# Cross-attention with a routed feed-forward: projecting the context instead of x, taking gate logits out of the score product, and another order around the first expert ranks

## The chip, the cores and the metric

The kernel runs on one core of one Trainium2 chip. The metric is the device time of one execution in microseconds (us). The engines of the core have names that the profile uses: PE (TensorE) multiplies matrices, DVE (VectorE) and ACT (ScalarE) work element by element, POOL (GpSimd) does small set-up work and scatters rows by indirect transfers, SP (SyncE) issues most transfers. PEld is PE's loading of the stationary operand. Each engine works through its own program in order, and waits on semaphores for the others.

## The reference

The input is x (32 sequences of 64 tokens, 128 features) and a context of the same shape. All numbers are 32-bit floats.

```python
# attention, causal, within each sequence of 64
xn = layernorm(x)
q, k, v = xn @ w_q, ctx @ w_k, ctx @ w_v
s = (q @ k.T) / sqrt(128);  s = where(causal, s, -inf)
x = x + softmax(s) @ v
# feed-forward: one shared expert and the best 2 of 8 experts, hidden size 512
xn = layernorm(x)
shared = silu(xn @ shared_w1.T) @ shared_w2.T
logits = xn @ gate_w.T
top_k_gates, top_k_idx = top_k(logits, 2);  gates = softmax(top_k_gates)
x = x + shared + sum over the 2 chosen experts e of gate_e * (silu(xn @ w1[e].T) @ w2[e].T)
```

## The kernel before

The 2048 tokens are 16 tiles of 128 tokens (two sequences each), four quads of 4 tiles, two groups of 8 tiles. With numbers counted from 0, group 0 holds quads 0 and 1.

**Loads.** SP issues, in one queue: the first weights; then for each group x of its two quads (512 KB each, once by features and once by tokens; semaphore `ld_x`), the remaining small weights after the first of them, and then the context of its two quads (256 KB each, `ld_cT`); then the shared expert's weights and all experts' weights.

**Attention.** The mean and the scale of the first layer norm are left out of the products: `w_q` is centred, and a row's scale `rstd1` multiplies the scores afterwards. PE folds both weights into one matrix `qk_w`, and `project_t(q)` multiplies x of a quad by it (`tT`, copied out of PSUM by ACT in `evacuate_t`). `score(g)` writes a causal mask into one PSUM bank and adds 16 products of 64x64, with `tT` as the stationary operand and the context moving. DVE's `softmax(g)` takes the maximum, subtracts it and multiplies by `rstd1`, which POOL makes by a power (`inverse_root`) from the variances of DVE's `statistics1(q)`. ACT takes the exponential, PE transposes the probabilities, and `attend(g)` multiplies them by the projected values in thirds of 3, 3 and 2 tiles. `residual(g)` on DVE divides by the row sum and adds x.

**Gate logits.** They are made before the second layer norm is known. The centred gate matrix `gw_c` (8 columns) is folded into the value projection, so that `attend` yields the attention's part of the logits. The part of x comes from `gate_x(q)`: 4 products of PE with a tile of x as the stationary operand and 8 columns moving. `logits_of(g)` adds the two.

**Routing.** `choose(g)` on DVE finds the best two experts of each token in a group (`chosen`). PE counts with `rank(g)` how many tokens ahead chose the same expert; DVE's `assign(g)` makes row numbers of that, and POOL sends 32 tiles of rows to a buffer in device memory that is sorted by expert, 16 for each group. After both groups `plan_blocks`, `number_slots`, `choose_slots`, `tabulate` and `read_tables` (DVE and PE in turn) build a table of 39 blocks of up to 128 rows of one expert. SP reads from the table which block of rows to load into `xg`.

**Feed-forward.** The second layer norm's result of a tile is written to `sent` by ACT (`normalise`; tiles 4 to 7 by POOL), transposed by PE (`transpose_x2n`, line 608) and copied by ACT to `x2nT`. The shared expert of a quad is `up(n)`: four chunks of 512 columns into two PSUM banks in turn (line 659), each followed by a Silu on ACT (`hidden`), and `down(n)`: 16 products for each quad's 4 tiles (line 672). Then come the 39 blocks: `turn_rows` (line 739) transposes 128 rows, `block_up` (line 745) and `block_down` (line 757) are four products each. After the last block PE does the shared expert for the last quad (`up`, `last_down`), while the scattered results are read back and added.

**What sets the order.** Each engine's order is the order of the calls in its own program, written out by hand. PE's stands at lines 694 to 732, then the blocks from 762 on; ACT's at 835 to 875; DVE's at 1103 to 1139. Every `pe.wait_ge` at the head of a step holds up all steps behind it on PE, and the same holds for the others. A few of PE's lines around the first ranks, for the sake of the names:

```python
attend(1)
transpose_x2n(0, 0)
rank(0)
up(0, 0, 2)
transpose_x2n(0, 1)
```

## Time and profile before

| | us |
|---|---|
| median of 3 runs (141.24 to 142.04) | 141.28 |
| the profiled execution | 141.44 |
| its span, from the first to the last instruction | 139.6 |

| engine | busy us | share of the span |
|---|---|---|
| PE | 132.1 | 95% |
| DVE | 87.7 | 63% |
| POOL | 84.7 | 61% |
| ACT | 52.9 | 38% |

Times in the profile count from the start of the span. Busy shares are averages over stages with different limits: an engine can be busy with work that nobody needs next. What sets the end is read from the chain of work that ended last: it is followed back from the last instruction, at each step to whatever released it. A row of a timeline gives the start, the time taken by the merged instructions, the engine, line and operation, what it writes and reads, and in square brackets how long the engine stood idle before it and who ended that. Matmuls are pipelined, so the next row of PE can start before the one above it has ended. A 32-bit product counts as two instructions.

### The profile page before, as it was taken

How to read it: one execution, taken by the hardware profiler on the slowest of the kernel's cores; microseconds unless marked ns; L12 is line 12 of the kernel's file. 1: busy time of each engine (PE TensorE's matmuls, PEld its weight loads, DVE VectorE, ACT ScalarE, POOL GpSimd, SP SyncE). 2: the span in 40 equal slices, each digit the busy share in tenths (PEclk: the TensorE clock that was granted, in tenths of full speed). 3: DMA queues.
4: the chain of work that ended last, by engine and by line, in shares of the span. 5: the costliest groups of instructions: out<-in, count | busy, mean ns of one | idle time of the engine just before them, and what ended most of it. 6: DMA issues, size and time to landing. Idle time of an engine off the chain costs nothing.

```text
span 139.6 us, 4279 instructions
## 1 busy us (share of the span) xinstructions
PE 132.1 (95%) x1083; PEld 117.9 (84%) x1084; DVE 87.7 (63%) x405; ACT 52.9 (38%) x97; POOL 84.7 (61%) x117
## 2 busy tenths in 40 slices
PE   5899999899998979999999999999999999999991
PEld 5676999643996459999999999999999999999490
DVE  6459789899888746455355544455655455552872
ACT  3133856886217820422333223333223333223420
POOL 5732504857778567877855777778777544555600
DMA  4999995001112325433332232323322222259552
GB/s 115 337 386 435 433 437 214 5 0 61 47 50 90 106 76 144 99 100 79 97 97 58 76 96 81 92 76 95 95 71 82 61 76 76 55 130 338 162 226 75
DMA packets 12909, 18.94 MB, mean 136 GB/s; under 512 B 2387, under 2 KB 9046, under 8 KB 12640
## 3 DMA queue, kind: packets, MB, share of 16 engines
q1 hardware_dynamic: 9904, 14.19, 31.0%
q0 software_dynamic: 2272, 4.27, 9.0%
q10 hardware_dynamic: 720, 0.34, 0.9%
q8 instruction: 5, 0.08, 0.2%
q14 instruction: 8, 0.07, 0.2%
HBM read 12.86 MB, written 6.38 MB: 138 GB/s over the span
## 4 chain that ended last, share of the span: by engine, by line
PE 84%; DVE 6%; DMA 4%; ACT 2%; SPq 1%; issue 1%; DVEq 0%
PE wide_ps L757 26%; PE bank L745 25%; PE bank L659 10%; PE wide_ps L672 8%; DMA acts_sb<-acts 4%; PE bank L739 3%; PE bank L683 2%; PE bank L520 2%; DVE x L941 2%; PE bank L570 2%; PE wide_ps L534 1%; DVE stat L910 1%; PE bank L608 1%; ACT x2nT L826 1%; ACT h_sb L833 1%
## 5 line engine op out<-in xcount | busy, mean ns | idle before, releaser
L495 POOL DMA_INDIRECT picked<-y_sb,goes_to x39 | 38.7, 993 | 19.5 <-DVE y_sb L1155 10.2
L879 ACT ACTIVATE hT<-bank 128x512 f32<-128x512 f32 x39 | 23.3, 597 | 54.6 <-PE bank L745 54.6
L757 PE MATMUL wide_ps<-w_sb,hT 128*128 x312 | 41.7, 277 | 0.0
L745 PE MATMUL bank<-xgT,w_blk 128*128 128x128 f32 x312 | 41.3, 275 | 0.0
L470 POOL DMA_INDIRECT routed<-sent,place x32 | 31.8, 994 | 11.8 <-issue 10.3
L757 PEld LDWEIGHTS wide_ps<-w_sb,hT 128*128 128x128 f32 x312 | 37.9, 192 | 0.5 <-issue 0.2
L745 PEld LDWEIGHTS bank<-xgT,w_blk 128*128 128x128 f32 x312 | 38.1, 192 | 0.1
L1155 DVE TENSOR_SCALAR y_sb<-wide_ps,row_gate 128x128 f32 (+1 forms) x39 | 13.7, 351 | 35.4 <-PE wide_ps L757 33.9
L1147 DVE COPY w_blk<-w_sb 128x512 f32 x39 | 17.1, 438 | 0.0
L659 PE MATMUL bank<-x2nT,w_sb 128*128 128x512 f32 x32 | 15.4, 610 | 1.0 <-ACT x2nT L826 0.7
L1146 DVE COPY xgT<-bank 128x128 f32<-128x128 f32 x39 | 11.0, 281 | 3.3 <-PE bank L739 3.3
L672 PEld LDWEIGHTS wide_ps<-w_sb,h_sb 128*128 128x128 f32 x96 | 11.1, 192 | 2.0 <-issue 2.0
L672 PE MATMUL wide_ps<-w_sb,h_sb 128*128 128x128 f32 x96 | 11.4, 276 | 0.7 <-ACT h_sb L833 0.7
L833 ACT ACTIVATE h_sb<-bank 128x512 f32<-128x512 f32 x16 | 9.4, 594 | 5.7 <-PE bank L659 5.7
L659 PEld LDWEIGHTS bank<-x2nT,w_sb 128*128 128x128 f32 x32 | 5.2, 189 | 7.6 <-ACT h_sb L833 4.3
L739 PE MATMUL bank<-ident,xg 128*128 128x128 f32 x39 | 10.8, 277 | 0.0
L442 POOL TENSOR_SCALAR var_eps<-mv 128x8 f32<-128x8 f32 (+1 forms) x4 | 1.0, 254 | 11.4 <-DVE mv L913 11.3
L820 ACT ACTIVATE sent<-x,shift,rstd 128x128 f32<-128x128 f32 x12 | 4.9, 480 | 5.4 <-DVE shift L957 5.4
L1149 DVE COPY row_gate<-xg 128x1 f32 (+1 forms) x39 | 5.7, 145 | 0.0
L443 POOL TENSOR_TENSOR rstd<-var_eps,minus_half 128x8 f32<-128x8 f32 (+1 forms) x4 | 5.4, 1359 | 0.3
L739 PEld LDWEIGHTS bank<-ident,xg 128*128 128x128 f32 x39 | 5.6, 143 | 0.1
L1150 DVE COPY goes_to<-xg 128x1 uint32 (+1 forms) x39 | 5.6, 143 | 0.0
(161 smaller groups left out, 139.6 us busy)
## 6 DMA issues: line engine op xcount, KB each, us to landing
w_sb<-w_cols SPq DMA_DIRECT2D x2, 2048.0 KB, 14.7
xg<-routed SPq DMA_DIRECT2D x39, 66.0 KB
acts_sb<-acts SPq DMA_DIRECT2D x4, 512.0 KB, 6.3
acts_sb<-acts SPq DMA_DIRECT2D x4, 256.0 KB, 6.8
acts_sb<-picked SPq DMA_DIRECT2D x2, 512.0 KB, 4.8
acts_sb<-picked SPq DMA_DIRECT2D x4, 256.0 KB, 3.7
picked<-y_sb,goes_to POOLq DMA_INDIRECT x39, 2.3
w_sb<-w_cols SPq DMA_DIRECT2D x2, 256.0 KB, 7.4
```

Source lines behind the costliest of these rows:

```text
L470: G.indirect_dma_start(routed, bass.IndirectOffsetOnAxis(place[:, i, k:k + 1].bitcast(U32), 0), sent[:, i, k, :], None).then_inc(sent_part ...
L495: G.indirect_dma_start(picked, bass.IndirectOffsetOnAxis(goes_to[:, b:b + 1], 0), y_sb[:, b, :], None, bounds_check=2 * T - 1, oob_is_err= ...
L659: mm(ps_up[m % 2][:], w1_sb[:, NE, c * P:(c + 1) * P], x2nT[:, q * QW:(q + 1) * QW], start=True, stop=True).then_inc(h_psum, 1)
L672: last = mm(ps_y[n][:, i * D:(i + 1) * D], h_sb[:, n % 2, c, i * P:(i + 1) * P], w2_sb[:, NE, c, :], start=(c == 0), stop=(c == HC - 1))
L739: nc.tensor.transpose(ps_xg[:, 0:P], xg[:, u, 0:D], ident[:]).then_inc(xg_psum, 1)
L745: last = mm(ps_hT[u][:, c * P:(c + 1) * P], w1_blk[:, u, c * P:(c + 1) * P], xgT[:, u, :], start=True, stop=True)
L757: last = mm(ps_yb[u][:, 0:D], hT[:, u, c * P:(c + 1) * P], w2_sb[:, bass.ds(e, 1), c, :].rearrange("p a d -> p (a d)"), start=(c == 0), st ...
L833: A(h_sb[:, n % 2, c, :], ps_up[(n * HC + c) % 2][:], ACT.Silu).then_inc(h_sbuf, 1)
L879: A(hT[:, u, :], ps_hT[u][:], ACT.Silu).then_inc(hT_done, 1)
L1146: V.tensor_copy(xgT[:, u, :], ps_xg[:, 0:P]).then_inc(xgT_done, 1)
L1147: V.tensor_copy(w1_blk[:, u, :], w1_sb[:, bass.ds(e, 1), :].rearrange("p a h -> p (a h)"))
L1155: V.tensor_scalar(y_sb[:, bass.ds(b, 1), :].rearrange("p a d -> p (a d)"), ps_yb[u][:, 0:D], gate, None, ALU.mult).then_inc(yb_ready, 1)
```

## The change

1. **The context is projected.** `project_k(q)` multiplies the context of a quad by the folded weights (transposed now) into `keys`; x itself is the stationary operand of the score product. SP issues the context of a group before its x.
2. **Gate logits out of the score product.** Each chunk of 64 keys gets 8 more columns, which hold `gw_c` (one copy by ACT for all 32 chunks). The score product then has 72 columns, and the last 8 are x times the gate matrix. DVE copies them to `x_gate` inside `softmax`. `gate_x` is gone. A group's scores now take two banks (`pair`), which both groups share: `score(1)` waits until DVE has read group 0 (`s_read`).
3. **Order at the start.** Value projections move: the first stands ahead of the first scores, the others are spread. On DVE `know_candidates` goes to the front, and `softmax(0)` ahead of the statistics of quads 2 and 3. POOL makes the two constants that `know_candidates` needs earlier.
4. **Order around the ranks and the third quad.** PE does the first chunk of `up(0)` before `rank(0)`. Products of the second quad's last tile stand between the transposes of the third quad; the last quad's transposes move behind the third quad's chunks, and ACT's `normalise` and `hidden` are interleaved. DVE adds the first quad's shared result before it reads the tables.

The diff, cut to its core (`...` marks what is left out):

```diff
                 quads = range(g * QG, (g + 1) * QG)
                 for q in quads:
-                    sp.dma_start(acts_sb[:, q, 0:2, :], acts[q, :, 0:2, :]).then_inc(ld_x[q], 16)
+                    sp.dma_start(acts_sb[:, q, 2, :], acts[q, :, 2, :]).then_inc(ld_cT[q], 16)
                     if q == 0:
                         sp.dma_start(w_sb[:, W_EARLY:W_ALL], w_small[:, W_EARLY:W_ALL]).then_inc(ld_w2, 16)
                 for q in quads:
-                    sp.dma_start(acts_sb[:, q, 2, :], acts[q, :, 2, :]).then_inc(ld_cT[q], 16)
+                    sp.dma_start(acts_sb[:, q, 0:2, :], acts[q, :, 0:2, :]).then_inc(ld_x[q], 16)
...
-            def project_t(q):
-
-                pe.wait_ge(ld_x[q], 16)
+            mm(ps_small[:, 0:D], wk_sb, wq_c[:], start=True, stop=True).then_inc(qkw_psum, 1)
+
+            def project_k(q):
+
+                pe.wait_ge(ld_cT[q], 16)
                 if q == 0:
                     pe.wait_ge(qkw_done, 1)
                 if q >= 2:
-                    pe.wait_ge(t_sbuf, q - 1)
-                mm(ps_t[q % 2][:], qk_w[:], x_cols_of(q), start=True, stop=True).then_inc(t_psum, 1)
+                    pe.wait_ge(keys_sbuf, q - 1)
+                mm(ps_t[q % 2][:], qk_w[:], c_cols(q * QW, QW), start=True, stop=True).then_inc(keys_psum, 1)
...
-                    pe.wait_ge(s_read, j + 1)
+                    pe.wait_ge(s_read, GROUPS)
...
-            def gate_x(q):
-
-                pe.wait_ge(ld_x[q], 16)
-                if q == 0:
-                    pe.wait_ge(gw_done, 1)
-                for i in range(q * QT, (q + 1) * QT):
-                    last = mm(ps_route[:, i * NE:(i + 1) * NE], acts_sb[:, q, 0, (i % QT) * P:(i % QT + 1) * P],
-                              gw_c[:], start=True, stop=True)
-                last.then_inc(xg_known, 1)
-
             def score(g):
-                pe.wait_ge(t_sbuf, QG * (g + 1))
+                pe.wait_ge(keys_sbuf, QG * (g + 1))
                 if g:
+                    pe.wait_ge(s_read, g)
+                else:
+                    pe.wait_ge(consts_done, 1)
+                    pe.wait_ge(gates_spread, 1)
                     pe.wait_ge(qkw_done, 1)
                     pe.wait_ge(gw_done, 1)
                     pe.wait_ge(vg_done, 1)
-                for q in range(QG * g, QG * (g + 1)):
-                    pe.wait_ge(ld_cT[q], 16)
-
-                mm(ps_s[g][:], ident_b[:], causal[:].unsqueeze(1).to_broadcast([P, GT, S]), start=True, stop=False)
-                for i in range(GT):
-                    for b in range(2):
-                        at = (g * GT + i) * P + b * S
-                        last = mm(ps_s[g][b * S:(b + 1) * S, i * S:(i + 1) * S], tT[:, at:at + S],
-                                  c_cols(at, S), start=False, stop=(i == GT - 1))
+                for q in range(QG):
+                    mm(pair[:, q, 0:QT * KW], ident_b[:], causal[:].unsqueeze(1).to_broadcast([P, QT, KW]),
+                       start=True, stop=False)
+                for q in range(QG):
+                    pe.wait_ge(ld_x[QG * g + q], 16)
+                    for i in range(QT):
+                        for b in range(2):
+                            at = i * P + b * S
+                            chunk = ((QG * g + q) * QT + i) * 2 + b
+                            last = mm(pair[b * S:(b + 1) * S, q, i * KW:(i + 1) * KW],
+                                      acts_sb[:, QG * g + q, 0, at:at + S], keys[:, chunk, :],
+                                      start=False, stop=(i == QT - 1))
                 last.then_inc(s_psum, 1)
...
             weigh_gates()
-            project_t(0)
-            gate_x(0)
-            project_t(1)
+            project_k(0)
+            project_k(1)
             weigh_values()
-            gate_x(1)
+            project_v(0, 0)
             score(0)
-            project_t(2)
-            project_t(3)
-            project_v(0, 0)
+            project_k(2)
+            project_k(3)
+            project_v(0, 1)
             score(1)
             transpose_probs(0)
-            project_v(0, 1)
             project_v(0, 2)
             attend(0)
-            gate_x(2)
-            gate_x(3)
+            project_v(1, 0)
+            project_v(1, 1)
             transpose_probs(1)
-            for j in range(3):
-                project_v(1, j)
+            project_v(1, 2)
             attend(1)
             transpose_x2n(0, 0)
+            up(0, 0, 1)
             rank(0)
-            up(0, 0, 2)
+            up(0, 1, 2)
             transpose_x2n(0, 1)
             up(0, 2, HC)
             up(1, 0, HC)
@@ -723,13 +729,16 @@
             down(1, 0, 1)
             rank(1)
             count()
-            down(1, 1, QT)
-            transpose_x2n(1, 0)
+            down(1, 1, QT - 1)
+            transpose_x2n(1, 0, 0, 2)
+            down(1, QT - 1, QT, 0, 2)
+            transpose_x2n(1, 0, 2, QT)
             number_slots()
+            down(1, QT - 1, QT, 2, HC)
             up(2, 0, 2)
             tabulate()
+            up(2, 2, HC)
             transpose_x2n(1, 1)
-            up(2, 2, HC)
...
+            down(2, 0, QT - 1)
             pe.wait_ge(x2nT_done, QUADS)
-            down(2, 0, QT - 1)
...
-            def evacuate_t(q):
-                act.wait_ge(t_psum, q + 1)
-                A(tT[:, q * QW:(q + 1) * QW], ps_t[q % 2][:], ACT.Copy).then_inc(t_sbuf, 1)
+            def evacuate_k(q):
+                act.wait_ge(keys_psum, q + 1)
+                A(keys[:, q * QW // S:(q + 1) * QW // S, 0:S], ps_t[q % 2].rearrange("p (k s) -> p k s", s=S),
+                  ACT.Copy).then_inc(keys_sbuf, 1)
...
+            act.wait_ge(gw_done, 1)
+            A(keys[:, :, S:S + NE], gw_c[:].unsqueeze(1).to_broadcast([P, T // S, NE]),
+              ACT.Copy).then_inc(gates_spread, 1)
+            evacuate_k(0)
+            evacuate_k(1)
             act.wait_ge(vg_psum, 1)
             A(wv_gw, ps_small[:, D + NE:D + 2 * NE], ACT.Copy).then_inc(vg_done, 1)
-            evacuate_t(2)
-            evacuate_t(3)
             act.wait_ge(consts_done, 1)
+            evacuate_v(0, 0)
+            evacuate_k(2)
+            evacuate_k(3)
             softmax_exp(0)
-            evacuate_v(0, 0)
+            evacuate_v(0, 1)
             evacuate_pT(0)
-            evacuate_v(0, 1)
             evacuate_v(0, 2)
             softmax_exp(1)
+            evacuate_v(1, 0)
             evacuate_pT(1)
-            for j in range(3):
-                evacuate_v(1, j)
+            evacuate_v(1, 1)
+            evacuate_v(1, 2)
...
             normalise(1, 0)
             evacuate_x2nT(1, 0)
             gate_turn(1)
-            normalise(1, 1)
+            normalise(1, 1, 0, 2)
             hidden(2, 0, 1)
+            normalise(1, 1, 2, QT)
+            hidden(2, 1, HC)
             evacuate_x2nT(1, 1)
-            hidden(2, 1, HC)
...
-                scores = ps_s[g][:].rearrange("p (i s) -> p i s", s=S)
-                link(V.reduce_max(s_max[:], scores, AX_X))
-                V.tensor_tensor(s_sb[:, g, :, :], scores, s_max[:].unsqueeze(2).to_broadcast([P, GT, S]),
+                tiles = slice(g * GT, (g + 1) * GT)
+                quads = s_sb[:, g, :, :].rearrange("p (q i) s -> p q i s", i=QT)
+                top = s_max[:].rearrange("p (q i) -> p q i", i=QT)
+                link(V.reduce_max(top, scored(0, S), AX_X))
+                V.tensor_copy(x_gate[:, tiles, :].rearrange("p (q i) e -> p q i e", i=QT), scored(S, KW))
+                V.tensor_tensor(quads, scored(0, S), top.unsqueeze(3).to_broadcast([P, QG, QT, S]),
                                 ALU.subtract).then_inc(s_read, 1)
...
-                dve.wait_ge(xg_known, QUADS)
-                x_part = ps_route[:, g * GT * NE:(g + 1) * GT * NE].rearrange("p (i e) -> p i e", e=NE)
-                link(V.tensor_tensor(logits[:], logits[:], x_part, ALU.add))
+                link(V.tensor_tensor(logits[:], logits[:], x_gate[:, g * GT:(g + 1) * GT, :], ALU.add))
...
+            know_candidates()
             statistics1(0)
             statistics1(1)
-            know_candidates()
+            softmax(0)
             statistics1(2)
-            softmax(0)
             statistics1(3)
             softmax(1)
             residual(0)
...
             assign(1)
+            add_shared(0).then_inc(acc_done, 1)
             read_tables()
             put_gates(1)
             copy_rows(1)
-            for n in range(QUADS - 2):
-                add_shared(n).then_inc(acc_done, 1)
+            add_shared(1).then_inc(acc_done, 1)
```

DVE's program from the end of `know_candidates` to the residual, before (`stat` and `mv` are the statistics, `s_max` and `s_sb` the softmax):

```order
L1048 TENSOR_TENSOR cand<-slot,own_start 128x1
L910 BN_STATS stat<-acts_sb 128x6 x4
L913 BN_AGGR mv<-stat 128x2 x4
L926 TENSOR_REDUCE s_max<-bank 128x8
L927 TENSOR_TENSOR s_sb<-bank,s_max 128x512
L931 TENSOR_TENSOR s_sb<-s_sb,rstd 128x512
L910 BN_STATS stat<-acts_sb 128x6 x4
L913 BN_AGGR mv<-stat 128x2 x4
L926 TENSOR_REDUCE s_max<-bank 128x8
L927 TENSOR_TENSOR s_sb<-bank,s_max 128x512
L931 TENSOR_TENSOR s_sb<-s_sb,rstd 128x512
```

and after, from the first statistics of x on:

```order
L925 BN_STATS stat<-acts_sb 128x6 x4
L928 BN_AGGR mv<-stat 128x2 x4
L925 BN_STATS stat<-acts_sb 128x6 x4
L928 BN_AGGR mv<-stat 128x2 x4
L943 TENSOR_REDUCE s_max<-pair 128x8
L944 COPY x_gate<-pair 128x64
L945 TENSOR_TENSOR s_sb<-pair,s_max 128x512
L949 TENSOR_TENSOR s_sb<-s_sb,rstd 128x512
L925 BN_STATS stat<-acts_sb 128x6 x4
L928 BN_AGGR mv<-stat 128x2 x4
L925 BN_STATS stat<-acts_sb 128x6 x4
L928 BN_AGGR mv<-stat 128x2 x4
```

The statistics of quad 2 stood ahead of the first softmax and now stand behind it, and there is one copy more in each softmax.

PE's program from the first transposes of the normalised tiles on, before (`chosen` rows are the ranks, `x2nT` rows the chunks of `up`):

```order
L608 MATMUL bank<-ident,sent 128x128 x4
L619 MATMUL bank<-chosen,before 128x64
L622 MATMUL bank<-chosen,ones_b 128x56
L622 MATMUL bank<-chosen,ones_b 128x48
L622 MATMUL bank<-chosen,ones_b 128x40
L622 MATMUL bank<-chosen,ones_b 128x32
L622 MATMUL bank<-chosen,ones_b 128x24
L622 MATMUL bank<-chosen,ones_b 128x16
L622 MATMUL bank<-chosen,ones_b 128x8
L659 MATMUL bank<-x2nT,w_sb 128x512 x2
L608 MATMUL bank<-ident,sent 128x128 x4
```

and after:

```order
L615 MATMUL bank<-ident,sent 128x128 x4
L667 MATMUL pair<-x2nT,w_sb 128x512
L627 MATMUL bank<-chosen,before 128x64
L630 MATMUL bank<-chosen,ones_b 128x56
L630 MATMUL bank<-chosen,ones_b 128x48
L630 MATMUL bank<-chosen,ones_b 128x40
L630 MATMUL bank<-chosen,ones_b 128x32
L630 MATMUL bank<-chosen,ones_b 128x24
L630 MATMUL bank<-chosen,ones_b 128x16
L630 MATMUL bank<-chosen,ones_b 128x8
L667 MATMUL pair<-x2nT,w_sb 128x512
```

One chunk has moved from behind the ranks to the front of them.

PE's program from the count behind the second ranks to the third quad's products, before (`h_sb` rows are `down`, `sent` rows the transposes, `one_hot` rows the tables):

```order
L630 MATMUL wide_ps<-chosen,ones_b 128x128
L672 MATMUL wide_ps<-w_sb,h_sb 128x128 x12
L608 MATMUL bank<-ident,sent 128x128 x4
L635 MATMUL wide_ps<-valid_b,before 128x1
L659 MATMUL bank<-x2nT,w_sb 128x512 x2
L642 MATMUL wide_ps<-one_hot,cand 1x39 x6
L608 MATMUL bank<-ident,sent 128x128 x4
L659 MATMUL bank<-x2nT,w_sb 128x512 x2
L672 MATMUL wide_ps<-w_sb,h_sb 128x128 x12
```

and after:

```order
L638 MATMUL wide_ps<-chosen,ones_b 128x128
L680 MATMUL wide_ps<-w_sb,h_sb 128x128 x8
L615 MATMUL bank<-ident,sent 128x128 x2
L680 MATMUL wide_ps<-w_sb,h_sb 128x128 x2
L615 MATMUL bank<-ident,sent 128x128 x2
L643 MATMUL wide_ps<-valid_b,before 128x1
L680 MATMUL wide_ps<-w_sb,h_sb 128x128 x2
L667 MATMUL pair<-x2nT,w_sb 128x512 x2
L650 MATMUL wide_ps<-one_hot,cand 1x39 x6
L667 MATMUL pair<-x2nT,w_sb 128x512 x2
L615 MATMUL bank<-ident,sent 128x128 x4
L680 MATMUL wide_ps<-w_sb,h_sb 128x128 x12
```

Four of the second quad's products now stand between and behind the third quad's transposes, in two pairs, and the last quad's transposes stand behind both last chunks.

## Rows read from the trace of the kernel before

**Rows 1.** The page's part 4: the chain's share of the span by engine.

```profile
PE 84%; DVE 6%; DMA 4%; ACT 2%; SPq 1%; issue 1%; DVEq 0%
```

**Rows 2.** The chain in order of time: start us, us, what.

```profile
2.17 5.70 DMA acts_sb<-acts
...
10.29 1.08 PE bank L570 x32
...
18.37 0.19 DVE rsum L939
```

**Rows 3.** Timeline of DVE, 7 to 18 us.

```profile
7.90 0.87 DVE L910 BATCH_NORM_STATS2 stat<-acts_sb 128x6 f32<-128x128 f32 x4 [1.32 <-DMA acts_sb<-acts]
...
10.46 0.87 DVE L910 BATCH_NORM_STATS2 stat<-acts_sb 128x6 f32<-128x128 f32 x4 [0.35 <-DMA acts_sb<-acts]
...
11.66 0.66 DVE L926 TENSOR_REDUCE s_max<-bank 128x8 f32<-128x512 f32 x1
...
13.08 0.69 DVE L931 TENSOR_TENSOR s_sb<-s_sb,rstd 128x512 f32<-128x512 f32 x1
13.69 0.87 DVE L910 BATCH_NORM_STATS2 stat<-acts_sb 128x6 f32<-128x128 f32 x4
...
17.24 0.69 DVE L931 TENSOR_TENSOR s_sb<-s_sb,rstd 128x512 f32<-128x512 f32 x1 [0.33 <-POOL rstd L443]
```

**Rows 4.** Timeline of POOL, 9 to 18 us: the two powers.

```profile
9.71 1.69 POOL L443 TENSOR_TENSOR rstd<-var_eps,minus_half 128x8 f32<-128x8 f32 x1
...
15.46 1.67 POOL L443 TENSOR_TENSOR rstd<-var_eps,minus_half 128x8 f32<-128x8 f32 x1
```

**Rows 5.** Timeline of PE, 19 to 30 us.

```profile
19.35 1.85 PE L553 MATMUL bank<-gw_c,acts_sb 128*128 128x8 f32 x16
21.05 1.07 PE L582 MATMUL bank<-ident,probs 128*128 128x128 f32 x8
...
27.42 0.20 PE L619 MATMUL bank<-chosen,before 128*128 128x64 bf16 x1 [0.67 <-DVE chosen L992]
27.46 0.32 PE L622 MATMUL bank<-chosen,ones_b 128*128 128x56 bf16 x7
27.64 1.96 PE L659 MATMUL bank<-x2nT,w_sb 128*128 128x512 f32 x4
29.44 0.60 PE L608 MATMUL bank<-ident,sent 128*128 128x128 f32 x4
```

**Rows 6.** Busy us by stretch: PE, PEld, DVE, ACT, POOL; PEclk, DMA share, GB/s.

```profile
24.00:26.00 2.00, 2.00 (x19) 2.00 (x19) 1.73 (x9) 1.75 (x6) 1.67 (x5) 1.00 0.02 8
```

**Rows 7.** Timeline of DVE, 23 to 39 us.

```profile
23.57 0.26 DVE L964 TENSOR_TENSOR logits<-wide_ps,rsum 128x48 f32<-128x48 f32 x2
...
28.10 0.22 DVE L1016 TENSOR_TENSOR rest<-bank,region_start 128x64 f32<-128x64 f32 x1
...
38.41 0.22 DVE L992 TENSOR_TENSOR chosen<-first,second 128x64 bf16<-128x64 f32 x1
```

**Rows 8.** Timeline of ACT, 26 to 45 us: copies of x2nT.

```profile
26.78 0.60 ACT L826 ACTIVATE x2nT<-bank 128x512 f32<-128x512 f32 x1 [0.42 <-PE bank L608]
...
43.62 0.60 ACT L826 ACTIVATE x2nT<-bank 128x512 f32<-128x512 f32 x1 [0.51 <-PE bank L608]
```

**Rows 9.** Timeline of PE, 44 to 54 us.

```profile
44.27 1.98 PE L659 MATMUL bank<-x2nT,w_sb 128*128 128x512 f32 x4 [0.68 <-ACT x2nT L826]
46.18 0.58 PE L642 MATMUL wide_ps<-one_hot,cand 128*1 128x39 f32 x12
46.69 0.66 PE L608 MATMUL bank<-ident,sent 128*128 128x128 f32 x4
...
48.52 1.12 PE L659 MATMUL bank<-x2nT,w_sb 128*128 128x512 f32 x2 [0.31 <-ACT h_sb L833]
50.38 2.92 PE L672 MATMUL wide_ps<-w_sb,h_sb 128*128 128x128 f32 x24 [0.73 <-ACT h_sb L833]
```

**Rows 10.** Timelines of DVE, SP and PE, 46 to 58 us: tables and block loads.

```profile
46.80 0.19 DVE L1083 TENSOR_SCALAR rows_needed<-wide_ps 1x39 int32<-1x39 f32 x1 [0.54 <-PE wide_ps L642]
...
49.70 0.36 SPq L371 DMA_DIRECT2D xg<-routed  x1
...
54.84 0.34 SPq L371 DMA_DIRECT2D xg<-routed  x1
...
57.49 0.33 PE L739 MATMUL bank<-ident,xg 128*128 128x128 f32 x1
```

**Rows 11.** Timeline of PE at the start: products of the unit matrix.

```profile
1.57 2.93 PE L506 MATMUL bank<-ident 128*128 128x128 f32 x12 [1.57 <-POOL ident L402]
```

## The prediction: what the change does to the time

> **What bounds the kernel now.** I read the shares of the chain of work that ended last, then that chain in order of time, then the timelines of single engines where the chain passes through them. TensorE (PE) has 84% of the chain and VectorE (DVE) 6% [rows 1]. The order in time shows that the 6% lie in one place [rows 2]: until 7.87 us the chain is a load, then PE, and from 18.37 to 27.42 us DVE alone, with residual, statistics, logits and the choice of experts of group 0. PE is as busy there, but with work that nobody waits for next: at 27.42 it has stood idle for 0.67 us until DVE's choice came [rows 5]. From 27.42 on the chain is nearly all PE. From 53.30 us (50.38+2.92 [rows 9]) it is the 39 expert blocks and the last feed-forward quarter, 86.3 us to the end of the span, which the change does not touch. So the question is when DVE reaches 18.37 and 27.42, and what happens between 27.42 and 53.30.
>
> **The change, step by step.** Times are those of the profiled execution, 141.44 us: 139.6 of span and 1.84 around it. The median of the runs is 141.28, 0.16 less.
>
> *TensorE work removed.* The gate products of two quads take about 1.7 us (PE goes from 19.35 to the next work at 21.05 [rows 5]), those of all four about 3.4. The later two lie in the stretch where the chain is DVE's and PE ends up waiting; the earlier two lie in the start, where loads decide. I count 0; if PE were the limit, it would be -1.7. The score columns grow from 64 to 72, an eighth of the 1.08 us of a group's products [rows 2], 0.14 us; the slack found below covers it.
>
> *Loads.* What must have landed before the scores of group 0 is the same six transfers in another order. Now DVE starts on x1 as it lands, at 7.90, and on x2 as it lands, at 10.46 [rows 3]; in these 2.56 us 1 MB came in, first the two context quads, then x2. After, x1 follows the context quads and so lands with the first half of that MB: 7.90+1.28=9.18. Bounds: 7.90 and 10.46.
>
> *First softmax.* DVE's multiplication by rstd needs the statistics of x1 and then GpSimd's power. Now x1's statistics start at 7.90 and rstd ends at 9.71+1.69=11.40, 3.50 later [rows 3, 4]; the statistics of x2 and the scores hide that, and the multiplication comes at 13.08. After, 9.18+3.50=12.68, and 0.11 from rstd's end (15.46+1.67=17.13) to DVE at 17.24: 12.79. The maximum (0.66), the new copy of the gate columns (0.2, from the 64-column row [rows 7]) and the subtraction (0.69, as the equal multiplication) fit in the wait: scores should be there 1.5 us after x1 at the latest (mask and products), at 10.7, and 1.6 later is 12.3. Slack 0.5, and 0.29 gained here.
>
> *Second softmax and residual.* The gain is lost again. In the new order both remaining statistics blocks stand behind the first softmax; before, one stood ahead of it. From 12.79: 0.61 for the multiplication (13.08 to 13.69), 1.20 for a block (10.46 to 11.66), 3.55 for the next block and everything to the second multiplication, GpSimd's power in it (13.69 to 17.24), and 0.61. Residual begins at 18.76, where it began at 18.37: **+0.39**. PE is not late for it: probabilities are ready 0.3 us earlier and one value projection less stands ahead of the first attention product. With x1 at 7.90 the scores (10.7) would bind instead, the first multiplication come at 12.3 and residual at 18.3 (-0.1); with x1 at 10.46 it is +1.7. From residual to the choice DVE's work is unchanged and sets the pace, so the choice comes at 27.75 and x2nT, now ready at 26.78+0.60=27.38 [rows 8], at 27.77.
>
> *Ranks behind the first chunk.* Now DVE takes up the ranks at 28.10, without a wait [rows 7]. After, PE starts the chunk at about 27.8, needs 0.90 for it (two took 27.64 to 29.44, when the four transposes start) and 0.36 for the ranks (27.42 to 27.78): with a hand-over DVE has them at 29.15 instead of 28.49. **+0.66** for DVE, 1.05 in all. PE gains nothing, as x2nT and the choice are ready together. Bounds: 0 (x2nT a chunk's time ahead of the choice) to 0.9. DVE then has no wait until 46.26 (46.80 less 0.54 [rows 10]), so the 1.05 is handed on: to GpSimd's sends, the second normalisation, the tables. PE itself is 0.4 late by then; the ranks of group 1, now at 39.75, still find their choice (38.41+0.22+1.05=39.68 [rows 7]).
>
> *The stretch 42 to 53 us.* ScalarE's copy of the third quad's x2nT ends at 43.62+0.60 [rows 8], and PE starts that quad's first chunk at 44.27 after 0.68 idle [rows 9]. Putting products of the second quad between the transposes fills idle time, but cannot move the chunk, whose input is 1.05 late: 45.32. From there the new order does pay. Now 44.27 to 50.38, 6.11 us, hold the chunks, the tables, four transposes and two waits for ScalarE (0.31 and 0.73). After: two chunks 1.80, tables 0.51 (46.18 to 46.69, when the transposes start), third chunk 0.90, last chunk with its Silu and hand-over 1.86 (48.52 to 50.38): 5.07, while the transposes run inside the last wait. **-1.04.** The cover: ScalarE must have applied Silu to the second chunk when the last one starts, at 48.5; by its rows (0.6 for a Silu, 0.85 for the two normalisations now ahead of it) it has between 48.4 and 48.6. If it is later, up to 0.8 of the gain goes.
>
> *First block loads.* DVE reads the tables at 46.80, and SyncE (SP) issues the first block's load at 49.70, 2.90 later [rows 10]. After, the tables come 1.1 late; the moved addition of the shared result (0.6) fits in DVE's 0.54 wait there. So 50.8. A load needs no more than 2.65 us: the fourth was issued at 54.84, and PE transposed its rows at 57.49. PE wants the first at 53.3: between in time and 0.2 late; I take 0.05.
>
> **Sum:** +0.39 + 0.66 - 1.04 + 0.05 = +0.06; 141.5 as profiled, 141.3 as median.
>
> **The rivals.**
> - *TensorE is the limit of the attention stretch.* Then the gate products' 1.7 us come off: 139.6. Against it: DVE's chain and PE's wait at 27.42. 0.07.
> - *DVE's delays are smaller.* x1 lands before 9, or the ranks' wait is hidden: 0.5 to 1.2 better, 140.1 to 140.8. For it: x1 has more time in the queue than now. 0.13.
> - *The delay is not made good.* Silu stands behind the normalisation on ScalarE, or block loads come 0.5 us later than I say: 0.6 to 1.2 worse, 141.9 to 142.5. For it: both covers are near 0. 0.13.
> - *The clock (slower).* Without gate products PE has nothing between the last value projection (about 21.7) and the second attention, which waits for DVE's logits (23.57+0.26, plus 0.39: after 24.2 [rows 7]); today it is busy throughout, at granted clock 1.00 [rows 6]. After its idle start, 12 passes of 128 columns took 2.93 us [rows 11], 0.24 each, where a 512-column pass of 0.45 is 0.11 for 128: the levels of 1.2 and 2.4 GHz. If the idle drops PE to the lower one, attention and transposes (24.05 to 26.74 with the waits, 2.35 of work) take 2.35 longer, less the waits 1.8, and the end is 143.1. It decides only if the low level lasts past 26.3, where the transposes fall due. Against it: the idle is 2.5 us at most. 0.10.
>
> The Trainium skill, "TensorE: Matmul & The Clock Gate", Part 1, says that the slow clock is the default and that a TensorE left idle falls back to it; by that rule the last rival would be the result, if the idle is long enough. The slow first passes agree; no run here yet shows a fall back.
>
> **How the numbers follow.** The forecast itself (140.9 to 141.9) has 0.57. The range 140.3 to 142.5 leaves out the first and the last rival, 0.17, and a little of the second. This kernel's measurement tells about 1% (1.4 us) from no change. Faster than 139.9 is the first rival and a little of the second, 0.09; slower than 142.7 is the clock and a little of the third, 0.12; within 1%, 0.79.
>
> **What the new profile would show.** Right: x1's statistics start near 9.2; both multiplications by rstd wait for GpSimd; residual begins near 18.8; DVE idles 0.5 to 0.7 us ahead of its first ranks addition; the third quad's first chunk starts near 45.3, its 12 products near 50.4, the first block's transpose near 53.4. Wrong: scores, not GpSimd, releasing the softmax; 128-column passes at 0.24 us after 24; SP's first block load later than 51; or blocks that take another time than now.

## The result, and the profile after

The changed kernel takes 142.57 us (median of 20 runs) where the kernel before takes 141.74 in the same comparison: a ratio of 1.0051, interval 1.0026 to 1.0075. So it is half a per cent slower: the interval leaves out 1, and the difference is less than the 1% that, by the prediction, one measurement of this kernel can tell from no change. The 142.57 lies 0.07 above the top of the range; the kernel before came out 0.46 us above the 141.28 on which that range was built, and less these 0.46 it is 142.11, inside it. A second comparison of the same two kernels gave 142.78 against 141.58, ratio 1.009 (1.0054 to 1.0126).

The changed kernel has two kinds of executions, and the medians mix them: in some TensorE's clock falls once, near 25 us, and in the others it doesn't. Both are shown. First, one in which it does not fall (span 140.9, before 139.6).

The page's part 4 of the changed kernel, the chain's share by engine:

```profile
PE 58%; DVE 20%; DMA 7%; POOL 4%; SPq 4%; issue 3%; ACT 2%; DVEq 0%; POOLq 0%; ACTq 0%
```

Before it was 84% PE and 6% DVE [rows 1]. The chain now keeps to DVE until 28 us, and between 42 and 57 us it runs over the tables, SP and a block's load instead of over PE's products.

Timeline of DVE, 7 to 49 us (start us, us, engine line op, what it writes and reads, idle before and who ended it):

```profile
8.59 0.87 DVE L925 BATCH_NORM_STATS2 stat<-acts_sb 128x6 f32<-128x128 f32 x4 [2.77 <-DMA acts_sb<-acts]
...
9.87 0.87 DVE L925 BATCH_NORM_STATS2 stat<-acts_sb 128x6 f32<-128x128 f32 x4
...
11.43 0.69 DVE L943 TENSOR_REDUCE s_max<-pair 128x8 f32<-128x512 f32 x1 [0.27 <-PE pair L576]
...
13.46 0.69 DVE L949 TENSOR_TENSOR s_sb<-s_sb,rstd 128x512 f32<-128x512 f32 x1 [0.49 <-POOL rstd L453]
...
18.78 0.69 DVE L949 TENSOR_TENSOR s_sb<-s_sb,rstd 128x512 f32<-128x512 f32 x1 [0.83 <-POOL rstd L453]
19.39 0.17 DVE L957 RECIPROCAL rsum<-wide_ps 128x3 f32<-128x3 f32 x1
...
28.00 0.36 DVE L1008 TENSOR_TENSOR chosen<-first,second 128x64 bf16<-128x64 f32 x1
...
29.84 0.22 DVE L1032 TENSOR_TENSOR rest<-bank,region_start 128x64 f32<-128x64 f32 x1 [0.66 <-PE bank L630]
...
48.45 0.17 DVE L1099 TENSOR_SCALAR rows_needed<-wide_ps 1x39 int32<-1x39 f32 x1
```

x of the second quad is there at 9.87, both multiplications by `rstd` wait for GpSimd, the residual starts at 19.39 (18.37 before [rows 2]), and the ranks are taken up at 29.84 after a wait of 0.66 (28.10 without one [rows 7]).

Timelines of PE and SP, 24 to 58 us, of the same execution:

```profile
24.89 2.15 PE L604 MATMUL wide_ps<-v_sb,pT 128*128 128x137 f32 x16 [2.50 <-DVE logits L982]
...
28.52 1.10 PE L667 MATMUL pair<-x2nT,w_sb 128*128 128x512 f32 x2 [0.78 <-ACT x2nT L836]
29.46 0.19 PE L627 MATMUL bank<-chosen,before 128*128 128x64 bf16 x1
...
45.85 1.98 PE L667 MATMUL pair<-x2nT,w_sb 128*128 128x512 f32 x4
...
50.94 2.94 PE L680 MATMUL wide_ps<-w_sb,h_sb 128*128 128x128 f32 x24 [0.25 <-ACT h_sb L843]
53.72 0.27 PE L748 MATMUL bank<-ident,xg 128*128 128x128 f32 x1
...
57.33 0.33 PE L748 MATMUL bank<-ident,xg 128*128 128x128 f32 x1 [1.15 <-DMA xg<-routed]
```

```profile
51.39 0.91 SPq L380 DMA_DIRECT2D xg<-routed  x2
...
53.61 0.33 SPq L380 DMA_DIRECT2D xg<-routed  x1
```

The third quad's first chunk starts at 45.85 (44.27 before) and its 12 products at 50.94 (50.38 before [rows 9]): 5.09 us between them instead of 6.11. The last row of PE is new: at the third block PE waits 1.15 us for rows whose load SP issued at 53.61. In the kernel before neither the first nor the third block waits. Its rows of PE, and of SP the third block's load:

```profile
53.14 0.27 PE L739 MATMUL bank<-ident,xg 128*128 128x128 f32 x1
...
55.31 0.30 PE L739 MATMUL bank<-ident,xg 128*128 128x128 f32 x1
```

```profile
51.93 0.33 SPq L371 DMA_DIRECT2D xg<-routed  x1
```

Now an execution in which the clock fell (144.32 us, span 142.6). Its stretches from 22 us on (from and to, length, busy us and instructions of PE, PEld, DVE, ACT, POOL; PEclk, DMA share, GB/s), then one stretch of the execution above, and the step of PE and DVE's wait for the ranks in the execution with the fall:

```profile
22.00:24.00 2.00, 0.58 (x6) 0.38 (x4) 1.93 (x13) 1.49 (x4) 0.15 (x1) 1.00 0.74 307
24.00:26.00 2.00, 0.92 (x4) 0.92 (x5) 1.83 (x13) 0.09 (x1) 1.67 (x5) 0.69 0.08 33
26.00:28.00 2.00, 2.00 (x11) 2.00 (x11) 1.73 (x9) 1.56 (x4) 1.66 (x4) 0.50 0.00 0
```

```profile
26.00:28.00 2.00, 1.69 (x13) 1.29 (x12) 1.73 (x8) 1.58 (x5) 1.66 (x4) 1.00 0.00 0
```

```profile
25.08 3.64 PE L604 MATMUL wide_ps<-v_sb,pT 128*128 128x137 f32 x16 [2.50 <-DVE logits L982]
```

```profile
31.26 0.23 DVE L1032 TENSOR_TENSOR rest<-bank,region_start 128x64 f32<-128x64 f32 x1 [1.87 <-PE bank L630]
```

The hole ahead of the second attention is 2.50 us in both executions. Here the granted clock drops to 0.50 behind it, the 1.2 GHz level, and the attention takes 3.64 us instead of 2.15. That reaches DVE, which needs the ranks next: it waits 1.87 us for them instead of 0.66. The stretch from 24 to 26 us had clock 1.00 and PE busy throughout before [rows 6]. The profiled execution with this fall has a mean granted clock of 0.988, and executions of 0.985 to 0.988 are counted as such below. A few of either kernel lie lower, at 0.963 to 0.976; why, is not shown. Ratios compare only executions up to 1.5% above the fastest of their kernel, so they are not the quotients of the medians, and three of the first comparison's four executions with the fall are left out of them.

### The profile page after: what moved, and what is told of

Its sections match the earlier page's. It is cut to its first block, busy times and chain, and to the rows that moved or that the text cites. A ratio compares the mean times of both kernels' runs of the same rounds, so it can differ in the third digit from the quotient of the medians.

```text
span 142.6 us, 4222 instructions
## 1 busy us (share of the span) xinstructions
PE 131.6 (92%) x1053; PEld 116.6 (82%) x1054; DVE 88.0 (62%) x407; ACT 53.0 (37%) x98; POOL 84.9 (60%) x117
## 4 chain that ended last, share of the span: by engine, by line
PE 60%; DVE 21%; DMA 7%; SPq 4%; issue 3%; POOL 3%; ACT 0%; DVEq 0%; POOLq 0%
PE wide_ps L766 25%; PE pair L754 16%; PE bank L754 8%; DVE stat L925 5%; DMA acts_sb<-acts 4%; DVE x L959 3%; PE pair L667 3%; PE bank L748 3%; DMA xg<-routed 3%; PE wide_ps L604 3%; POOL rstd L453 2%; PE bank L691 2%; DVE mv L928 2%; SPq L362 1%; DVE s_sb L949 1%
## 5 line engine op out<-in xcount | busy, mean ns | idle before, releaser
L505 POOL DMA_INDIRECT picked<-y_sb,goes_to x39 | 39.0, 1000 | 19.2 <-DVE y_sb L1171 10.7
L894 ACT ACTIVATE hT<-pair 128x512 f32<-128x512 f32 x26 | 15.5, 597 | 38.2 <-PE pair L754 38.2
L754 PE MATMUL pair<-xgT,w_blk 128*128 128x128 f32 x208 | 27.6, 276 | 0.1
L754 PEld LDWEIGHTS pair<-xgT,w_blk 128*128 128x128 f32 x208 | 25.3, 192 | 0.3 <-issue 0.3
L667 PE MATMUL pair<-x2nT,w_sb 128*128 128x512 f32 x32 | 15.4, 613 | 0.9 <-ACT x2nT L836 0.8
L894 ACT ACTIVATE hT<-bank 128x512 f32<-128x512 f32 x13 | 7.8, 597 | 16.9 <-PE bank L754 16.9
L754 PE MATMUL bank<-xgT,w_blk 128*128 128x128 f32 x104 | 13.7, 275 | 0.0
L754 PEld LDWEIGHTS bank<-xgT,w_blk 128*128 128x128 f32 x104 | 12.6, 192 | 0.0
L748 PE MATMUL bank<-ident,xg 128*128 128x128 f32 x39 | 10.7, 274 | 1.5 <-DMA xg<-routed 1.5
L843 ACT ACTIVATE h_sb<-pair 128x512 f32<-128x512 f32 x16 | 9.5, 592 | 6.0 <-PE pair L667 6.0
L667 PEld LDWEIGHTS pair<-x2nT,w_sb 128*128 128x128 f32 x32 | 5.2, 189 | 6.9 <-ACT h_sb L843 3.5
L604 PE MATMUL wide_ps<-v_sb,pT 128*128 128x137 f32 x32 | 5.7, 349 | 2.5 <-DVE logits L982 2.5
```

Of the source, the lines that this page charges most:

```text
L505: G.indirect_dma_start(picked, bass.IndirectOffsetOnAxis(goes_to[:, b:b + 1], 0), y_sb[:, b, :], None, bounds_check=2 * T - 1, oob_is_err= ...
L604: last = mm(o_tile(i, 0, EXT), pT[:, i, :], v_sb[:, g * GT + i, :], start=True, stop=True)
L667: mm(ps_up[m % 2][:], w1_sb[:, NE, c * P:(c + 1) * P], x2nT[:, q * QW:(q + 1) * QW], start=True, stop=True).then_inc(h_psum, 1)
L748: nc.tensor.transpose(ps_xg[:, 0:P], xg[:, u, 0:D], ident[:]).then_inc(xg_psum, 1)
L754: last = mm(ps_hT[u][:, c * P:(c + 1) * P], w1_blk[:, u, c * P:(c + 1) * P], xgT[:, u, :], start=True, stop=True)
L894: A(hT[:, u, :], ps_hT[u][:], ACT.Silu).then_inc(hT_done, 1)
```

## The experiments

All times were taken in the same way, each beside the kernel before on the same chip.

**The changed kernel once more**, unaltered, so that the parts below are read beside it.

> The changed kernel once more, unaltered, to have its trace beside those of its variants and to see how its executions spread. Theory D (VectorE's delays): the statistics of x1 start near 10.1 us instead of the 9.2 of the prediction, because x lands later than worked out; residual starts 1.2 later than before, the first ranks reach VectorE 1.9 later (at 30.0), the last stretch gives 1.0 back, and an execution in which the clock stays at 1.00 ends 0.3 to 1.0 us later than the kernel before. Theory C (clock): the idle of TensorE between the last value projection and the second attention product drops the clock in a part of the executions; those show a mean granted clock of 0.97 to 0.99 and end 2 to 3 us later. If C is right about half of the executions show a clock below 1.00; if not, none does.

142.78 us, ratio 1.009 (1.0054 to 1.0126); three of its 7 executions have a mean clock of 0.986 to 0.988. The three have a median of 142.86, the three with a full clock 142.70, so the fall costs little here and not the 2 to 3 us that were expected. Its trace is the one shown above without the fall. Two things are settled by it: the ranks' delay on DVE is the predicted 0.66, and the start of the residual is 1.02 late, not 0.39.

**Ranks ahead of the chunk again.**

```diff
-            up(0, 0, 1)
             rank(0)
-            up(0, 1, 2)
+            up(0, 0, 2)
```

> The changed kernel with the ranks of group 0 ahead of the first chunk again, as in the kernel before. Theory D: VectorE reaches its ranks 0.66 us earlier, everything that hangs on it (second normalisation, tables, first block loads) comes 0.66 earlier, and undisturbed executions end 0.5 to 0.7 us earlier than those of the changed kernel. Rival: the delay was already made good by the order of the third quad, and the time moves less than 0.2. Neither touches the clock: the share of executions with a clock below 1.00 stays.

142.36 us, ratio 1.0011 (0.9966 to 1.0056), with the fall in 7 of its 12 executions. Timelines of DVE and PE:

```profile
29.00 0.21 DVE L1031 TENSOR_TENSOR rest<-bank,region_start 128x64 f32<-128x64 f32 x1
```

```profile
45.00 1.98 PE L667 MATMUL pair<-x2nT,w_sb 128*128 128x512 f32 x4
...
56.19 0.33 PE L747 MATMUL bank<-ident,xg 128*128 128x128 f32 x1 [0.85 <-DMA xg<-routed]
```

Without the wait the ranks are taken up 0.84 earlier than in the changed kernel, and that reaches the third quad's first chunk (45.00 instead of 45.85) whole. The four executions with a full clock have a median of 141.19, which is 1.5 less than the 142.70 of the changed kernel and not 0.5 to 0.7; what gave the rest, this run does not show. Those with the fall have 142.44, 1.25 more than those without. The third block waits for its rows here too.

**TensorE kept busy in the hole**: ten products of the unit matrix with itself, ahead of the second attention, into a bank that nothing reads then.

```diff
             project_v(1, 2)
+            fill_hole(10)
             attend(1)
```

> The changed kernel with ten products of the unit matrix by itself (0.22 us each, into a free part of a PSUM bank, never read) between the last value projection and the second attention product, so that TensorE has no idle stretch there; nothing is left out. Theory C: every execution shows a granted clock of 1.00 and none ends 2 to 3 us late; the second attention product takes 1.9 us in the trace and not 3.6. Undisturbed executions keep their time within 0.2 us. If the clock fell for another reason, it falls here too in about half of the executions.

142.04 us, ratio 1.0013 (0.9975 to 1.0052). No execution of 12 has a mean clock under 0.998. The stretch and the steps on PE:

```profile
24.00:26.00 2.00, 1.72 (x15) 1.53 (x15) 1.79 (x12) 0.34 (x1) 1.68 (x4) 1.00 0.00 0
```

```profile
22.16 2.39 PE L583 MATMUL bank<-ident 128*128 128x128 f32 x20
24.83 2.15 PE L608 MATMUL wide_ps<-v_sb,pT 128*128 128x137 f32 x16 [0.28 <-DVE logits L987]
```

With the hole filled, the clock fell in none of these executions. Their time did not stay within 0.2 us: the median is 142.04, where the changed kernel's executions without the fall have 142.70. And they lie between 140.70 and 143.13 at a full clock, so the fall is not the only thing that makes an execution 2 us longer; the long ones have no trace here. The third block's load and the third block in the profiled execution:

```profile
53.55 0.33 SPq L380 DMA_DIRECT2D xg<-routed  x1
```

```profile
56.10 0.33 PE L753 MATMUL bank<-ident,xg 128*128 128x128 f32 x1
```

PE finds the rows there without a wait, 2.55 us after the issue. The count of the clock over all kernels agrees with the filled hole. With the hole left as it is (the changed kernel twice, ranks ahead, one context transfer, the first part alone) 22 of 56 executions have a mean clock of 0.985 to 0.988; with the hole filled (five kernels, 54 executions) none, and without a hole (the kernel before and the two versions of it, 105 executions) none. What decides whether one execution falls, with the same 2.50 us of idling, no run here shows.

**The new order of the third quad alone**, put into the kernel before (PE's, ACT's and DVE's part of it, with nothing else of the change).

```diff
-            down(1, 1, QT)
-            transpose_x2n(1, 0)
+            down(1, 1, QT - 1)
+            transpose_x2n(1, 0, 0, 2)
+            down(1, QT - 1, QT, 0, 2)
+            transpose_x2n(1, 0, 2, QT)
             number_slots()
+            down(1, QT - 1, QT, 2, HC)
             up(2, 0, 2)
             tabulate()
-            transpose_x2n(1, 1)
             up(2, 2, HC)
+            transpose_x2n(1, 1)
...
```

> The kernel before with only the new order around the third quad (transposes split, normalisation and Silu interleaved, the last quad's transposes behind the last chunks, the first shared result added ahead of the tables). By the prediction's step this is worth 1.04 us: the 12 products of the third quad start at 49.4 instead of 50.38 and the kernel takes 140.3 where it takes 141.3. Rival: the first block loads, which come no earlier (first one issued at 49.7), then bind, and no more than 0.3 is left.

140.89 us, ratio 0.9932 (0.99 to 0.9964): faster by 0.96 us. Timelines of PE and SP:

```profile
44.25 1.98 PE L660 MATMUL bank<-x2nT,w_sb 128*128 128x512 f32 x4
...
49.35 1.83 PE L673 MATMUL wide_ps<-w_sb,h_sb 128*128 128x128 f32 x14 [0.25 <-ACT h_sb L837]
```

```profile
52.13 0.27 PE L743 MATMUL bank<-ident,xg 128*128 128x128 f32 x1
...
54.36 0.27 PE L743 MATMUL bank<-ident,xg 128*128 128x128 f32 x1
...
56.74 0.33 PE L743 MATMUL bank<-ident,xg 128*128 128x128 f32 x1
```

```profile
49.79 0.36 SPq L371 DMA_DIRECT2D xg<-routed  x1
...
52.16 0.33 SPq L371 DMA_DIRECT2D xg<-routed  x1
```

The chunk starts where it did (44.25), the 12 products 1.03 earlier, and the first block 1.01 earlier (53.14 before). SP's first load, at 49.79, did not move with it (49.70 before [rows 10]). The fourth block's rows are transposed at 56.74 instead of 57.49: of the 1.01 us 0.75 is left there, and 0.52 at the last feed-forward quarter of this one execution. The third block finds its rows without a wait, 2.20 us after the issue of its load (52.16 to 54.36).

**One transfer for a group's context**, 512 KB where the changed kernel has two of 256 KB, so that SP comes to x one issue earlier.

```diff
-                for q in quads:
-                    sp.dma_start(acts_sb[:, q, 2, :], acts[q, :, 2, :]).then_inc(ld_cT[q], 16)
...
+                sp.dma_start(acts_sb[:, g * QG:(g + 1) * QG, 2, :],
+                             acts[g * QG:(g + 1) * QG, :, 2, :].rearrange("q p w -> p q w")).then_inc(ld_cT[g], 16)
...
```

> The changed kernel with the context of a group's two quads brought in by one transfer of 512 KB instead of two of 256 KB; nothing else differs. Theory L (issue): x comes late in the changed kernel because four small transfers stand ahead of it on SP, so that x0 is issued only at 2.65 us and the transfer engines run partly empty between 4.3 and 5.5. With one issue less x0 goes out at 2.17, the statistics of x0 start at about 8.1 instead of 8.6, residual starts 0.5 earlier, and undisturbed executions end 0.3 to 0.6 earlier than those of the changed kernel. Rival: x comes late because the bytes ahead of it take their time, whatever their order; then the start moves by less than 0.15 us and the time stays.

The time is inconclusive: its six executions lie between 141.31 and 146.75 us and give no ratio. The trace, of the one of 141.81, tells when x lands. Bytes moved from 4 to 5 us, one line each of before, the changed kernel, and this one (last column GB/s):

```profile
4.00:5.00 1.00, 1.00 (x7) 1.00 (x5) 0.00 (x0) 0.04 (x1) 0.73 (x5) 1.00 1.00 352
```

```profile
4.00:5.00 1.00, 1.00 (x7) 1.00 (x5) 0.21 (x2) 0.04 (x1) 0.70 (x5) 1.00 0.91 234
```

```profile
4.00:5.00 1.00, 1.00 (x7) 1.00 (x5) 0.20 (x2) 0.04 (x1) 0.73 (x5) 1.00 1.17 377
```

DVE's timeline of it:

```profile
7.78 0.87 DVE L925 BATCH_NORM_STATS2 stat<-acts_sb 128x6 f32<-128x128 f32 x4 [1.94 <-DMA acts_sb<-acts]
...
9.03 0.87 DVE L925 BATCH_NORM_STATS2 stat<-acts_sb 128x6 f32<-128x128 f32 x4
...
18.88 0.17 DVE L957 RECIPROCAL rsum<-wide_ps 128x3 f32<-128x3 f32 x1
```

x lands 0.8 earlier than in the changed kernel (7.78 and 9.03 instead of 8.59 and 9.87), and the residual 0.51 earlier. By the prediction's arithmetic x at 9.03 puts the residual at 18.61; it is 18.88, since with x this early the scores (11.36) come last and not GpSimd's power. So most of the lateness is the landing time. The rates spread from execution to execution. In the profiled ones with the changed kernel's order of loads they are 164 to 300 GB/s in this stretch (seven traces), with the context in one transfer 269 to 377 (three), with the order of before 283 to 352 (three). The landing does not: DVE starts on the second quad's x at 9.77 to 10.06, 8.82 to 9.06 and 7.57 to 7.90.

**Three things undone together**: ranks ahead of the chunk, the hole filled, one context transfer.

> The changed kernel with all three repairs: one transfer for the context of a group, the products of the unit matrix in TensorE's idle stretch, and the ranks of group 0 ahead of the first chunk. If the delays add up as theory D has it (0.5 for the load, 0.66 for the ranks, the clock), it ends 1.2 to 1.6 us earlier than the changed kernel, at 141.0 to 141.5 where the kernel before takes 141.6; the third block load no longer holds up TensorE, or by less than 0.4 us. Rival: a further wait, the block loads above all, stands behind them, and less than 0.7 is won.

141.38 us, ratio 0.9938 (0.9904 to 0.9972). Six of the 12 executions lie between 140.20 and 140.83, five between 143.08 and 144.56, all at a mean clock near 1.00. The profiled execution is a long one (143.08): the four passes of its first projections take 3.76 us, as in the next run. The other long ones have no trace. Its third block waits 0.62 us for its rows, where less than 0.4 was expected.

**The same, and DVE's statistics of quad 2 between the first softmax's subtraction and its multiplication**, where DVE otherwise waits for GpSimd's power.

```diff
             softmax(0)
             statistics1(2)
+            softmax_scale(0)
             statistics1(3)
             softmax(1)
+            softmax_scale(1)
...
```

> As the run with the three repairs, and in addition VectorE's first softmax is split: the statistics of quad 2 stand between its subtraction and its multiplication by rstd, where VectorE waits for GpSimd. Theory D: VectorE's wait of 0.5 us there is filled, the second softmax's multiplication comes 0.4 to 0.5 us earlier (near 17.8), and so does all that follows: 140.6 to 141.0. Rival: x2 has not landed by then (it lands near 12.4), the statistics wait as long as the multiplication did, and nothing moves.

140.99 us, ratio 0.9909 (0.9872 to 0.9947), from 139.72 to 143.95. The profiled execution is one of 142.04. Timelines of PE and DVE at the start:

```profile
6.29 3.76 PE L530 MATMUL bank<-acts_sb,qk_w 128*128 128x512 f32 x4
```

```profile
13.27 0.69 DVE L947 TENSOR_REDUCE s_max<-pair 128x8 f32<-128x512 f32 x1 [2.93 <-PE pair L576]
```

The four passes of the first projections take 0.94 us each, after PE stood idle for 0.52 us for the small weights; in the other profiled executions that project the context, but for the long one just named, the four take 1.96 to 2.90 together, 0.49 to 0.73 each. Here the scores come 2 us later, and DVE waits 2.93 us for them. So with one large context transfer the small weights can land later, and in both profiled long executions the slow start goes with that. That the wait makes the passes slow was not tried.

**The ranks behind the chunk alone**, put into the kernel before.

```diff
-            rank(0)
-            up(0, 0, 2)
+            up(0, 0, 1)
+            rank(0)
+            up(0, 1, 2)
```

> The kernel before with only the ranks of group 0 behind the first chunk. By the prediction's step VectorE waits 0.6 to 0.7 us for them, the third quad's first chunk starts 0.66 later (44.9) and the kernel ends 0.5 to 0.7 us later. Rival: VectorE's delay is absorbed by slack ahead of the third quad and the time moves less than 0.2.

142.27 us, ratio 1.0037 (1.0009 to 1.0066). Timelines of DVE and PE:

```profile
28.76 0.23 DVE L1017 TENSOR_TENSOR rest<-bank,region_start 128x64 f32<-128x64 f32 x1 [0.79 <-PE bank L622]
```

```profile
44.77 1.98 PE L659 MATMUL bank<-x2nT,w_sb 128*128 128x512 f32 x4 [0.68 <-ACT x2nT L827]
```

The ranks come 0.66 later (28.10 before), the third quad's first chunk 0.50 later. This part costs 0.5 us by itself and gives nothing.

**The first part alone**: the context projected and gates in the score product, with the ranks and the third quad as before.

> The first part of the change alone: the context is projected, gates come out of the score product, loads in the new order; ranks stand ahead of the first chunk and the third quad's order is that of before. Theory (the parts add up: first softmax late by 1.0 us because x lands late, ranks 0.66, third quad -1.0): the residual near 19.4, the first ranks near 29.0 without a wait, third quad's first chunk near 45.2, its 12 products near 51.1, first block transposed near 54; span near 140.6 to 141.0, ratio to the kernel before 1.006 to 1.010, and a third to half of the executions with a mean granted clock below 0.99, since PE's hole is there. Rival (the whole is not the sum; this part costs nothing once ranks are back in place): ratio 0.997 to 1.003. Rival (the hole comes from a combination with the ranks' place): all clocks above 0.99.

142.88 us, ratio 1.009 (1.0053 to 1.0127), with the fall in 6 of 11 executions. DVE reaches the residual at 19.38, as in the whole change:

```profile
19.38 0.17 DVE L951 RECIPROCAL rsum<-wide_ps 128x3 f32<-128x3 f32 x1
```

This execution has the fall (clock 0.987), and in it the third quad's first chunk starts only at 46.52, where 45.2 was expected. This part is the costly one. The three ratios add up: +0.90% for it, +0.37% for the ranks and -0.68% for the third quad make +0.59%, where the whole measured +0.51% and +0.9%; both intervals hold +0.59, which is itself known to about 0.6 either way. The rival in which this part is free falls.

**The best of it with separate context transfers**: ranks ahead, the hole filled, DVE's statistics moved into its wait, and the loads as the change has them.

> After, with ranks first, ten products of the unit matrix in the hole ahead of the second attention, and the statistics of quad 2 between the first softmax's subtraction and its multiplication; the context quads land by their own transfers, as in after. Theory (in the version with one 512 KB context transfer the first projections start later and run at the lower clock for longer, 3.76 us, which made its long executions): here the first projections begin at 5.8 and take 2.3 to 2.9 us, no long executions at full clock, median 140.4 to 141.0 where before has 141.3 to 141.7, ratio 0.992 to 0.997; residual near 19.0. Rival (the long executions come from elsewhere, as from the blocks' loads): a third of the executions over 1.5% longer with mean clock near 1.0, as with the one transfer.

140.51 us, ratio 0.9913 (0.9869 to 0.9957); all 8 executions between 139.76 and 141.58, no long ones. It is the best version, 0.9% ahead of the kernel before. Timelines of PE and DVE:

```profile
5.60 1.96 PE L530 MATMUL bank<-acts_sb,qk_w 128*128 128x512 f32 x4
```

```profile
18.58 0.17 DVE L964 RECIPROCAL rsum<-wide_ps 128x3 f32<-128x3 f32 x1
```

The first projections run at full speed from 5.60 on. The residual comes at 18.58, 0.81 earlier than in the changed kernel though x lands as late as there, since a block of statistics now stands in DVE's wait for GpSimd. That is still 0.2 behind the kernel before; what wins is the third quad's new order. The new order alone, in the kernel before, measured 0.9932: with these intervals the projection of the context adds nothing that is shown.

**The same with more products at the start**: four pairs of passes of the unit matrix instead of one, ahead of the gate weights.

> The kernel of the run before this one with four pairs of passes with the unit matrix, where it has one, between the projection of the weights and the first gate weights: TensorE is kept busy while the first context lands. Theory (the clock of the first projections depends on what TensorE did before them): the first projections take 2.0 to 2.4 us where they took 2.3 to 2.9, but start 0.5 later at the low level's 0.24 us a pass (three more products of two passes, 0.7 to 1.4 us in all); scores no earlier than with one pair, and the end equal within 0.5 us: ratio 0.990 to 1.000. Rival (the level of the start is the same whatever is put there): first projections 2.3 to 2.9 us long and 0.7 later, the scores late, ratio 0.996 to 1.004.

140.76 us, ratio 0.9944 (0.991 to 0.9978). PE's timeline:

```profile
5.86 1.96 PE L530 MATMUL bank<-acts_sb,qk_w 128*128 128x512 f32 x4
```

The projections take the same 1.96 us as without them, so this comparison tells nothing on the level at the start: it was the higher one in both profiled executions. The longer start costs nothing that can be told.

## Why the prediction was right, and where not

The forecast, no difference that one measurement can tell, held, but the sum behind it did not. The sum is +0.06; the profiled execution without the fall lies 1.26 above the kernel before (142.70 and 141.44), and both comparisons show a loss, of 0.5 and 0.9%. The steps that lose and the step that gains do offset each other, as forecast, but two terms lost more than was worked out, and that the time stayed within 1% is partly luck. Two of the named signs of being wrong came: SP's first block load later than 51 (51.39), and, in the executions with the fall, PE's passes at the low clock after 24. Point by point:

- **TensorE work removed, 0: right.** PE stands idle for 2.50 us ahead of the second attention, so most of the removed 3.4 us became waiting.
- **Loads, x at 9.18: wrong by 0.69.** It landed at 9.87. The spacing of x1 behind x0 (1.28) is as worked out, but the step took over the landing of the kernel before and left out when SP comes to x. Behind four small transfers SP comes to the first large one at 2.65 us, and in this execution only 234 GB/s flow from 4 to 5 us where 352 did. With the context in one transfer x lands at 8.82 to 9.06 in three traces. How much of that is the issue and how much the rate, the runs do not part.
- **Softmax and residual, +0.39: mis-sized by that landing alone**, +1.02. The rest of the step's arithmetic held: 9.87 + 3.50 + 0.11 = 13.48 for the first multiplication, at 13.46, both multiplications wait for GpSimd (0.49 and 0.83), and from the residual to the ranks DVE takes 9.79 us without the wait (29.84 - 0.66 - 19.39), 9.73 before [rows 2, 7]. Only the scores were put too early: DVE waits for them until 11.43, where 10.7 was assumed, and that decides nothing while x is late.
- **Ranks, +0.66: right.** DVE's wait is 0.66 in the changed kernel; alone, the ranks come 0.66 later after a wait of 0.79; with the ranks ahead they come 0.84 earlier. In the execution with the fall the wait is 1.87, a case that the step did not have. Where the changed kernel's choice is 1.02 late and the ranks 0.66 and more, the third quad's first chunk is 1.58 late.
- **Third quad, -1.04: right.** 5.09 us against the 5.07 of the sum, and ScalarE's wait is 0.25.
- **First block loads, +0.05: the other term that was too small.** The sum followed the first block's load, and that fits: tables at 48.45 and SP's load at 51.39, 2.94 later for the 2.90 assumed. But the gain of the third quad moves PE and not SP: PE's first block is 0.58 late, SP's first load 1.69. The cover of the third load, from its issue to the time at which PE wants its rows, shrinks from 3.38 us (51.93 to 55.31) to 2.57 (53.61 to 57.33 less the wait of 1.15). By itself that is not too little: 2.55 was enough with the hole filled, and 2.20 with the third quad's order alone. What failed besides is the load's time, as "no more than 2.65 us" was read from one load for which PE did not wait. The chain of the changed kernel, in order of time, gives another:

```profile
53.61 3.67 DMA xg<-routed
```

It was 4.05 us in the execution with the fall and 3.38 with the ranks ahead, with waits of 1.53 and 0.85 on PE. So at the third block this term is 0 to 1.53 in these executions, not 0.05, and what sets it is how long one load takes. That the loads are slow because of what else is in flight (the tail rows, GpSimd's sends) was not tried. The Trainium skill, "DMA: Bandwidth & Descriptors", section "Latency and other measured facts", says that memory answers more slowly under load; the range of at most 2.20 to 4.05 us for like loads does not contradict it, and no run here shows the cause.
- **The clock, 0.10 as a rival: it is not a rival but a share of the executions.** Its mechanism is shown by the runs: the place (the hole), the level (0.50), and its disappearance when the hole is filled. It happens in about four executions of ten (22 of 56), and costs 1.5 us in the first comparison (medians 143.85 and 142.37), 0.2 in the second, 1.25 with the ranks ahead and 0.6 in the first part alone, for the 1.8 worked out. "The idle is 2.5 us at most" was no argument against it. The Trainium skill, "TensorE: Matmul & The Clock Gate", Part 1, says that a TensorE left idle falls back to the slow clock. The 22 executions agree with that; of the other 34, with the same hole, 28 keep a mean clock of 0.997 or more.

Added up for the execution without the fall, +1.02 + 0.66 - 1.02 = +0.66 stands against 0.58 at the first block (53.72 for 53.14). The third block is 2.02 late (57.33 for 55.31): the wait of 1.15, and the overlap of blocks that is lost around it. The end of the blocks is only 1.39 late (130.67 for 129.28), since from the fourth block to the last quarter the kernel before took 71.79 us and the changed one 71.15. No edit touches that stretch, and where the profiled execution of the kernel before lost the 0.64 was not followed up.

The rival in which the delay is not made good (141.9 to 142.5) describes the executions without the fall better than the forecast itself (140.9 to 141.9): their median is 142.37 in the first comparison, and 141.91 less the 0.46 by which the kernel before came out higher. Its reason is in part what happened, as block loads came late; its other reason, a late Silu on ScalarE, did not come (the wait there is 0.25).

The prediction's chances treated the clock as one case of the kernel or none. A better statement would have been a time for either kind of execution and a share.

## What to carry to other kernels

Work that is taken off an engine which does not set the pace leaves a hole there, and on TensorE a hole can cost time where the work cost none; look at what fills the hole, and count the clock over many executions instead of one. When a reordering pulls one engine ahead, look at the next thing that engine will wait for, for the whole row of loads and not only the first: with the third quad's order alone PE was pulled ahead by 1.01 us, found SP's block loads where they were, and kept 0.75 at the fourth block. And take a load's time from several loads, not from one. When loads change places at the start of a kernel, work with the time at which the first large transfer is issued, not with the bytes alone.

## What the runs showed of the hardware

- The same 2.50 us hole of TensorE ended with the granted clock at 1.00 in one execution and at 0.50 in another, and over all kernels with this hole 22 of 56 executions had the fall.
- At the start a 512-column pass took 0.49 us in some executions and 0.94 in others (1.96 and 3.76 us for four, and 2.25 to 2.90 in five more), and these stretches carry a granted clock of 1.00 in the rows. So the slow passes at the start are not seen in that column, while the fall at 25 us is. Why, no run shows.
- With four small transfers ahead of the first large one the second quad's x landed at 9.77 to 10.06 us, with the two context transfers made one at 8.82 to 9.06, although the bytes ahead of it are the same. SP issued the small ones 0.47 us apart (1.71, 2.17, 2.65). The rate from 4 to 5 us was 164 to 300 against 269 to 377 GB/s, so the two overlap.
- The 66 KB load of the third block took 4.05 and 3.67 us from its issue to its landing in two executions of the changed kernel. With the hole filled and nothing else changed it took at most 2.55, and in the kernel with the third quad's order alone at most 2.20.
